# A two-layer graph kernel: right rows four to a PSUM bank, the output bias folded into the rows, and the self-loop score split between the attention loop and a block behind it

### Which function is being tuned?

```python
def _L1_gnn_ref(x, edge_index, edge_attr, W_l, b_l, W_r, b_r, W_e, att, bias):
    loop_sum = jax.ops.segment_sum(edge_attr, dst, num_segments=n)
    cnt = jax.ops.segment_sum(jnp.ones((src.shape[0],), x.dtype), dst, num_segments=n)
    loop_attr = loop_sum / jnp.maximum(cnt, 1.0)[:, None]
    ...
    x_l = (x @ W_l + b_l).reshape(n, H, C)
    x_r = (x @ W_r + b_r).reshape(n, H, C)
    e = (ea_f @ W_e).reshape(-1, H, C)
    s = jax.nn.leaky_relu(x_l[src_f] + x_r[dst_f] + e, negative_slope=NEG_SLOPE)
    alpha = jnp.einsum('ehc,hc->eh', s, att)
    amax = jax.ops.segment_max(alpha, dst_f, num_segments=n)
    ex = jnp.exp(alpha - amax[dst_f])
    denom = jax.ops.segment_sum(ex, dst_f, num_segments=n)
    alpha = ex / denom[dst_f]
    msg = x_l[src_f] * alpha[:, :, None]
    out = jax.ops.segment_sum(msg, dst_f, num_segments=n)
    return out.reshape(n, H * C) + bias
x = _layernorm(x + _L0_gnn_ref(x, edge_index, L0_gnn_W, L0_gnn_b), axis=-1)
x = _layernorm(x + _L1_gnn_ref(x, edge_index, edge_attr_128, ...), axis=-1)
```

### What does the change do?

- The edge means no longer pass through `nodes`. In `attend`, for 13 pairs of tiles, PE transposes two tiles of the edge sums into unused columns of the bank `ps_back` in the fifth step of a group of six, ACT copies them, PE multiplies them by `w_e` in the sixth, and ACT scales the product back into `attr_sum` and finishes x1 of the two tiles at the start of the next group.
- The right rows are made four to a PSUM bank, with one semaphore count for four. PE gets a 512-column matmul of zeros in every step of the main loop of `nodes`, where it had them in some steps.
- The output bias is added to the left bias and subtracted from the right one; x1 gets no bias.
- The loop scores leave `nodes`. Behind its last gather POOL adds left and right rows to the edge part, ACT (behind its own loop) makes the two parts of the leaky ReLU, POOL adds them and multiplies by `att`, and DVE (behind its own loop) reduces, chunk by chunk, all inside `attend`.
- `EARLY` goes from 5 to 1. The clearing of `message_sum` moves from DVE at the start of `attend` to POOL at the start of `nodes`. Some semaphores of `finish` are merged.

```diff
-EARLY = 5
+EARLY = 1
@@ nodes, vector
-                    step.inc(dve.tensor_copy(m.bias[:], ps_row[:, D:2 * D]))
-                    step.inc(dve.tensor_copy(b_lr[:], ps_row[:, 2 * D:4 * D].rearrange("p (s d) -> p s d", s=2)))
+                    link(dve.tensor_copy(b_lr[:], ps_row[:, 2 * D:4 * D].rearrange("p (s d) -> p s d", s=2)))
+                    step.inc(dve.tensor_tensor(b_lr[:, 0, :], b_lr[:, 0, :], ps_row[:, D:2 * D], ALU.add))
+                    link(dve.tensor_tensor(b_lr[:, 1, :], b_lr[:, 1, :], ps_row[:, D:2 * D], ALU.subtract))
...
+                if 0 <= i - LX - 1 < NT:
+                    store_left(i - LX - 1)
...
-                if 0 <= i - LX < NT:
-                    store_left(i - LX)
-            for n in range(NT):
-                dve.wait_ge(product, NT + n + 1)
-                dve.scalar_tensor_tensor(m.src_sum[:, n, 0:D], ps_p[n % 2][:, 0:D], rstd[:, side(n)], b_lr[:, 1, :],
-                                         ALU.mult, ALU.add).then_inc(added, 1)
-            dve.wait_ge(added, 2 * NT)
+            for q in range(0, NT, SIDE):
+                dve.wait_ge(product, NT + q // SIDE + 1)
+                for n in range(q, min(q + SIDE, NT)):
+                    right = ps_p[q // SIDE % 2][:, (n - q) * D:(n - q + 1) * D]
+                    last = dve.scalar_tensor_tensor(m.src_sum[:, n, 0:D], right, rstd[:, side(n)], b_lr[:, 1, :],
+                                                    ALU.mult, ALU.add)
+                last.then_inc(added, 1)
+            dve.wait_ge(added, NT + -(-NT // SIDE))
             dve.wait_ge(left_stored, NT)
-            for c in range(NCH):
-                s = square[:, chunk(c), :]
-                dve.wait_ge(squared, NT + (c + 1) * CH)
-                link(dve.tensor_tensor(s, s, m.x[:, chunk(c), :], ALU.add))
-                link(dve.tensor_tensor(s, s, m.src_sum[:, chunk(c), 0:D], ALU.add))
-                link(dve.scalar_tensor_tensor(s, s, SLOPE, s, ALU.mult, ALU.max))
-                link(dve.tensor_tensor(s, s, repeat(m.att[:], 1, CH), ALU.mult))
-                step.inc(dve.tensor_reduce(m.loop_score[:, chunk(c), :], ...))
-                dve.wait_ge(sqrt_done, NCH + (c + 1) * CH)
-                step.inc(dve.tensor_tensor(m.x1[:, chunk(c), :], m.x1[:, chunk(c), :], repeat(m.bias[:], 1, CH), ALU.add))
@@ nodes, tensor
-                elif k < LY:
+                if k < LX:
                     pe.matmul(ps_x[0][:], m.zeros[:, 0:P], m.zeros[:], start=True, stop=True)
                 else:
-                    pe.wait_ge(added, NT)
-                    pe.matmul(ps_p[0][:], m.zeros[:, 0:P], m.zeros[:], start=True, stop=True)
-                if k >= LX:
                     multiply_y(k - LX)
...
+                    pe.matmul(ps_row[:], m.zeros[:, 0:P], m.zeros[:], start=True, stop=True)
+            pe.wait_ge(added, NT)
+            for q in range(0, NT, SIDE):
+                if q >= 2 * SIDE:
+                    pe.wait_ge(added, NT + q // SIDE - 1)
+                for n in range(q, min(q + SIDE, NT)):
+                    mm = pe.matmul(ps_p[q // SIDE % 2][:, (n - q) * D:(n - q + 1) * D], y_t[:, n, :], w_c[:, 1, :],
+                                   start=True, stop=True)
+                mm.then_inc(product, 1)
@@ attend, gpsimd
             steps(pool, one_step)
+            pool.wait_ge(edge_taken, 2 * len(pairs))
+            for c in range(NT // CH):
+                some = slice(c * CH, (c + 1) * CH)
+                s = m.attr_sum[:, some, 0:D]
+                pool.tensor_tensor(s, s, m.x[:, some, :], ALU.add).then_inc(loop_step, 1)
+                pool.wait_ge(loop_step, 4 * c + 1)
+                pool.tensor_tensor(s, s, m.src_sum[:, some, 0:D], ALU.add).then_inc(loop_step, 1)
+                pool.wait_ge(loop_bent, 2 * (c + 1))
+                pool.tensor_tensor(s, bent_loop[:, 0], bent_loop[:, 1], ALU.add).then_inc(loop_step, 1)
+                pool.wait_ge(loop_step, 4 * c + 3)
+                pool.tensor_tensor(s, s, repeat(m.att[:], 1, CH), ALU.mult).then_inc(loop_step, 1)
@@ attend, scalar
+            def copy_edges(k):
+                act.wait_ge(edge_in_psum, 2 * k + 1)
+                n = len(pairs[k])
+                act.copy(edge_t[:, 0:n, :], ps_b[:, edge_cols:edge_cols + n * P].rearrange("p (n d) -> p n d", d=P)).then_inc(
+                    edge_taken, 1)
+
+            def scale_rows(k):
+                act.wait_ge(edge_in_psum, 2 * k + 2)
+                for i, n in enumerate(pairs[k]):
+                    act.activation(m.x1[:, n, :], m.x1[:, n, :], ACT.Identity, bias=m.shift[:, n:n + 1],
+                                   scale=m.rstd[:, n:n + 1])
+                    ins = act.activation(m.attr_sum[:, n, 0:D], ps_b[:, edge_cols + i * P:edge_cols + (i + 1) * P],
+                                         ACT.Identity, scale=m.degree[:, 1, n:n + 1])
+                ins.then_inc(edge_taken, 1)
...
+                if edge_pair(off, 5) is not None:
+                    copy_edges(edge_pair(off, 5))
+                if edge_pair(off - B, 0) is not None:
+                    scale_rows(edge_pair(off - B, 0))
...
             steps(act, one_step)
+            for c in range(NT // CH):
+                act.wait_ge(loop_step, 4 * c + 2)
+                s = m.attr_sum[:, c * CH:(c + 1) * CH, 0:D]
+                act.activation(bent_loop[:, 0], s, ACT.Copy, scale=SLOPE).then_inc(loop_bent, 1)
+                act.activation(bent_loop[:, 1], s, ACT.Relu, scale=1.0 - SLOPE).then_inc(loop_bent, 1)
@@ attend, vector
-            dve.memset(m.message_sum[:], 0.0).then_inc(preset, 1)
...
             steps(dve, one_step)
+            for c in range(NT // CH):
+                some = slice(c * CH, (c + 1) * CH)
+                dve.wait_ge(loop_step, 4 * c + 4)
+                dve.tensor_reduce(m.loop_score[:, some, :],
+                                  m.attr_sum[:, some, 0:D].rearrange("p n (h c) -> p n h c", h=H), AX.X, ALU.add)
@@ attend, tensor
+                k = edge_pair(off, 4)
+                if k is not None:
+                    pe.wait_ge(rescaled, grp)
+                    for i, n in enumerate(pairs[k]):
+                        mm = pe.transpose(ps_b[:, edge_cols + i * P:edge_cols + (i + 1) * P], m.attr_sum[:, n, 0:D], m.ident[:])
+                    mm.then_inc(edge_in_psum, 1)
+                k = edge_pair(off, 5)
+                if k is not None:
+                    pe.wait_ge(edge_taken, 2 * k + 1)
+                    for i, n in enumerate(pairs[k]):
+                        mm = pe.matmul(ps_b[:, edge_cols + i * P:edge_cols + (i + 1) * P], edge_t[:, i, :], m.w_e[:],
+                                       start=True, stop=True)
+                    mm.then_inc(edge_in_psum, 1)
```

More of the change, by code:

```diff
@@ L1136, in nodes @@
     NCH = NT // CH
-    LY, LX, LB = 7, 12, 2
+    LY, LX, SIDE = 7, 12, 4
     assert NCH * CH == NT
@@ L1149, in nodes @@
         mean_t = [sb(f"mean_t{b}", [P, P]) for b in range(4)]
-        edge_t = [sb(f"edge_mean_t{b}", [P, P]) for b in range(4)]
-        y_t = m.message_sum[:].rearrange("p n w -> p (n w)")[:, 0:NT * P].rearrange("p (n d) -> p n d", d=P)
-        square = sb("square", [P, NT, D])
+        y_t = sb("y_turned_rows", [P, NT, D])
         deviation = sb("deviation", [P, D])
-        minus_mean, var, rstd, shift = (sb(name, [P, NT]) for name in ("minus_mean", "var_n", "rstd_n", "shift_n"))
-        degree = sb("degree", [P, 2, NT])
+        minus_mean, var = (sb(name, [P, NT]) for name in ("minus_mean", "var_n"))
+        rstd, shift, degree = m.rstd, m.shift, m.degree
         w_c = sb("w_centered", [P, 2, D])
@@ L1165, in nodes @@
             sem("y_turned"), sem("y_copied"), sem("left_product"), sem("left_stored"))
+        cleared = sem("sums_cleared")
         squared, sqrt_done, table_out = sem("squared_n"), sem("sqrt_done"), sem("table_out")
@@ L1235, in _ @@
                     find_scale((i - LX) // CH)
-                if 0 <= i - LX < NT:
-                    store_left(i - LX)
-            for n in range(NT):
-                dve.wait_ge(product, NT + n + 1)
-                dve.scalar_tensor_tensor(m.src_sum[:, n, 0:D], ps_p[n % 2][:, 0:D], rstd[:, side(n)], b_lr[:, 1, :],
-                                         ALU.mult, ALU.add).then_inc(added, 1)
-            dve.wait_ge(added, 2 * NT)
-            dve.wait_ge(left_stored, NT)
-            for c in range(NCH):
-                s = square[:, chunk(c), :]
-                dve.wait_ge(squared, NT + (c + 1) * CH)
-                link(dve.tensor_tensor(s, s, m.x[:, chunk(c), :], ALU.add))
-                link(dve.tensor_tensor(s, s, m.src_sum[:, chunk(c), 0:D], ALU.add))
-                link(dve.scalar_tensor_tensor(s, s, SLOPE, s, ALU.mult, ALU.max))
-                link(dve.tensor_tensor(s, s, repeat(m.att[:], 1, CH), ALU.mult))
-                step.inc(dve.tensor_reduce(m.loop_score[:, chunk(c), :], s.rearrange("p n (h c) -> p n h c", h=g.H),
```

(54 more changed lines are left out.)

### Where does the old version spend its time?

How to read it: one execution, slowest core, us unless ns; L and a number is a source line. 1 busy time by engine, 2 the same in 40 slices (tenths; PEclk the granted TensorE clock), 3 DMA queues, 4 the chain that set the end, 5 groups by cost and what they waited for, 6 DMA issues and landing times. The chain is left out here.

```text
span 1364.4 us, 29632 instructions
## 1 busy us (share of the span) xinstructions
PE 1049.4 (77%) x7964; PEld 945.8 (69%) x7964; DVE 1093.9 (80%) x2241; ACT 829.1 (61%) x2354; POOL 909.6 (67%) x898
## 2 busy tenths in 40 slices
PE   6586798689779799767748888888888888788760
PEld 4375698588679688666637777777777777777640
DVE  8877797888888565556778898888888988988956
ACT  4260497389468777615747666666666666666416
POOL 0677777777777777730456777777777777777204
PEclk9696599989988999997858999999999999999975
DMA  2111334334433444411223333333333333333001
GB/s 70 37 49 51 102 109 112 112 96 118 114 95 102 123 134 134 133 54 57 64 61 102 101 102 101 101 100 100 97 100 98 97 99 100 100 99 88 22 1 47
DMA packets 154724, 122.10 MB, mean 89 GB/s; under 512 B 19931, under 2 KB 139960, under 8 KB 154568
## 3 DMA queue, kind: packets, MB, share of 16 engines
q1 hardware_dynamic: 126888, 63.47, 16.4%
q0 software_dynamic: 27680, 56.74, 15.0%
HBM read 116.90 MB, written 3.24 MB: 88 GB/s over the span
## 5 line engine op out<-in xcount | busy, mean ns | idle before, releaser
L492 POOL DMA_INDIRECT gathered<-in_x,row_idx x416 | 430.7, 1035 | 156.5 <-issue 124.7
L1499 POOL DMA_INDIRECT xl<-xl_rows,src_idx x429 | 436.6, 1018 | 146.3 <-issue 130.1
L1777 PE MATMUL ps_cs<-w_e,attr_t 128*125 128x128 f32 x904 | 181.4, 284 | 0.0
L1778 PE MATMUL ps_cs<-src_sum,onehot_ct 128*125 x904 | 181.0, 284 | 0.0
L503 ACT ACTIVATE apart<-column,dst_lo 125x128 f32<-125x128 f32 x452 | 143.9, 390 | 19.8 <-DVE dst_lo L873 15.2
L1041 PE MATMUL ps_g<-gathered,onehot_s 128*128 x1040 | 155.5, 297 | 0.0
L1512 ACT ACTIVATE apart<-column,dst_lo 125x128 f32<-125x128 f32 x452 | 144.2, 394 | 14.1 <-PEq L1139 14.1
L1041 PEld LDWEIGHTS ps_g<-gathered,onehot_s 128*128 128x128 f32 x1040 | 142.4, 212 | 4.9 <-issue 0.2
L1777 PEld LDWEIGHTS ps_cs<-w_e,attr_t 128*125 128x125 f32 x904 | 143.2, 199 | 0.0
L1778 PEld LDWEIGHTS ps_cs<-src_sum,onehot_ct 128*125 128x125 f32 x904 | 142.5, 198 | 0.0
L1523 ACT COPY attr_t<-ps_ce 128x500 f32<-128x500 f32 x113 | 64.9, 574 | 124.9 <-PE ps_ce L1739 124.9
(11 more groups left out here) (338 smaller groups left out, 2293.5 us busy)
## 6 DMA issues: line engine op xcount, KB each, us to landing
attr<-in_ea SPq DMA_DIRECT2D x452, 62.5 KB
attr_c<-in_ea SPq DMA_DIRECT2D x452, 62.5 KB
xl<-xl_rows,src_idx POOLq DMA_INDIRECT x449
gathered<-in_x,row_idx POOLq DMA_INDIRECT x416, 3.4
xl_rows<-x_nodes SPq DMA_DIRECT2D x5, 320.0 KB, 2.5
out<-x SPq DMA_DIRECT2D x4, 320.0 KB
out<-x SPq DMA_DIRECT2D x1, 256.0 KB
gathered<-in_src SPq DMA_DIRECT2D x1, 207.5 KB
```

Source lines behind the costliest of these rows:

```text
L492: pool.indirect_dma_start(out=rows[:, k % (RING_G * U), 0:P], out_offset=None, in_=a["x"], in_offset=bass.IndirectOffsetOnAxis(ap=row_idx[ ...
L1499: pool.indirect_dma_start(out=xl[off % RING][:, u, :], out_offset=None, in_=m.xl_rows, in_offset=bass.IndirectOffsetOnAxis(ap=m.src_idx[:, ...
L1777: pe.matmul(out, attr_t[off % 2][:, u, :], m.w_e[:], start=True, stop=False)
L1778: mm = pe.matmul(out, onehot_t[off % 2][:, u, :], m.src_sum[:, bass.ds(numbers_of["node", off][u], 1), 0:P], start=False, stop=True)
```

### How long did it take before?

| what | value |
| --- | --- |
| median of 3 runs (lowest, highest) | 1368.46 us (1368.22, 1373.43) |
| the profiled execution, its time and its span | 1366.2 us, 1364.4 us |
| busy share of the span: PE, PEld, DVE, ACT, POOL | 77%, 69%, 80%, 61%, 67% |
| `nodes` in the trace, first to last instruction | 616.8 to 699.3 us |
| end of the last DVE add in `attend` | 1325.4 us |
| between 800 and 1250 us (inside `attend`), busy of 450 us: PE, DVE, ACT, POOL | 371.8, 401.6, 290.7, 346.9 us |
| ACT copy of 128x500 f32 out of PSUM, mean of 113 | 574 ns |
| indirect gather in `attend`, mean of 429 and idle before them in all | 1018 ns, 146.3 us |

### What was predicted before the run?

VectorE was taken to bound the node block behind the left rows. Node block gain, late gathers, loop scores, insertions and clock: 1368.5 - 29.6 + 4.5 + 30.3 + 2 - 1 = 1374.7 us; predicted 1374.5 us, range 1361 to 1386 us.

### Did it help?

Slower: a run takes 2.8% more time than it did.

The changed kernel took 1411.03 us (median of 3 runs, 1407.92 to 1412.89) against 1368.46 us: the ratio is 1.0284, 95% interval 1.0241 to 1.0327. The change makes the kernel 2.8% slower. Its profiled execution took 1411.03 us with a span of 1409.2 us, 44.8 us more than the span before.

What follows compares the result with a forecast made beforehand.

Steps and rivals of the forecast that it cites:

- the right rows take about 8.6 us alone: Node block, behind the left rows: only 25 right rows remain on VectorE, at 0.345 us each, 8.6 us instead of 38.2.
- ScalarE reaches its leaky ReLU only behind its last loop instruction, and the chunks follow serially: Behind the attention loop: loop scores run as a serial chain GpSimd, ScalarE, GpSimd, five chunks at 7.5 us, adding 30.3 us.
- the first score sum comes 29.6 us earlier: Node block, behind the left rows: moving work out of VectorE's stretch takes about 29.6 us off the path.
- products of zeros in every step may hold the clock up and save 1 us: Node block: zero matmuls in every step may hold up PE's granted clock, -1 us.
- the 13 insertions into the attention loop meet idle time and cost 2 us: Attention loop: the 13 insertions meet idle time on ScalarE, with 2 us allowed.
- the late gathers cost 4.5 us: Start of the attention loop: 16 gathers move behind the node block's end; group 6 lands late and the delay stays, +4.5 us.
- the kernel might come out at 1361 us: Whole kernel, faster case: GpSimd operations of 1.2 us, gathers costing 2 us, clock saving 4 us in node block; chance 0.13.

### Why was the prediction wrong?

The forecast was 1374.5 us, between 1361 and 1386 us, as a gain in the node block that is nearly cancelled by the tail, the work behind the attention loop. The kernel took 1411.03 us. Two terms of the sum were right, the others were missing or too small.

The main cause: the loop scores, 24.7 us with the bias in the node block, became a serial chain behind the attention loop that takes 36.2 us of the span, 30.1 us of operations and 6.1 us more idle time at the block's end. Without them the kernel took 1366.4 us instead of 1411.0 us, a ratio of 0.997 (0.994 to 1.0) to the kernel before. The trace has it against a gain of 30.3 us in the node block, so what turns nearly a draw into 2.8% are the smaller costs: 11.4 us in the loop up to the last left row, and 6.3, 14.0 and 3.4 us at the start, in the middle and at the end of the attention loop.

- **That the right rows take about 8.6 us alone: right.** They took 7.2 us from first to last in one stretch, instead of 13.5 us, and the 24.7 us of loop scores and bias left the node block.
- **That ScalarE reaches its leaky ReLU only behind its last loop instruction, and the chunks follow serially: right.** The estimate was 30.3 us, the trace has 30.1 us, at 7.5 us a chunk. That it met so closely is partly luck: four operations of 1.4 us and a pair of 1.5 us, the terms it named, make 7.1 us and not 7.5; the trace reaches 7.5 us because GpSimd's operations took up to 1.53 us, with short gaps between them. The Trainium skill, "GPSIMD Engine Reference", section "Elementwise — side-by-side cycle accounting", puts a two-input GpSimd operation at about 2.6 cycles an element; for 640 elements at its 1.2 GHz that is an estimate of 1.39 us. This trace has 1.40 to 1.54 us.
- **That the first score sum comes 29.6 us earlier: wrong, it came 13.9 us earlier.** The step that failed was to take the node loop up to the last left row as unchanged, even as 1 us faster by the added products of zeros. The diff stores each left row one step later. TensorE's product of left rows in step k then waits for a store that VectorE makes behind the sum of the same step, and that sum waits for TensorE's product of the same step. Before, that sum waited for a product of TensorE's step k-1. The loop becomes a closed chain within a step, TensorE pauses in each, and in this trace its granted clock stayed at 0.50 for 25 us (1.2 of 2.4 GHz): 55.6 instead of 44.2 us. With the early store put back alone the loop took 41.4 us at a granted clock of 1.00 and the kernel 1395.7 us, a ratio of 1.0175 to the kernel before; the late store alone in the kernel before gave a loop of 49.5 us and cost 0.49% (0.1% to 0.88%). The two parts can be told apart by the trace of the kernel without the loop scores, whose loop is the same code: its clock stayed at 1.00 and the loop took 47.7 us. So in single traces the closed chain is worth 6.3 us at the full clock, and the low clock 7.9 us on top. With the clock low, each product of zeros added 0.42 us to a step (2.62 against 2.20 us). In this trace 3.1 us more were lost ahead of the node block, where the code is the same, and 1.9 us from the block's end to the first sum.
- **That products of zeros in every step may hold the clock up and save 1 us: not so with the late store, and possible without it.** In three of the four traces with both, the clock fell to 0.50 all the same. With the early store and the zeros it was 1.00 from 641 to 661 us, where the kernel before had 0.61 to 0.84, and the loop took 41.4 against 44.2 us, in one trace of each.
- **That the 13 insertions into the attention loop meet idle time and cost 2 us: wrong.** VectorE's wait for the score rows went from 0.92 to 1.8 us in most groups of six steps, and a group from 31.9 to about 32.8 us. The reading of ScalarE's idle time missed what comes between: TensorE needs 3.8 us for a fast step and VectorE 3.9 us, so TensorE's 0.45 us for the edge products, and ScalarE's four scalings ahead of the next one-hot matrix, push the score rows back at once. With the insertions removed the span of the loop fell by 9.1 us, and the kernel's ratio to the one before from 1.0284 to 1.0207 (1.0153 to 1.0261).
- **That the late gathers cost 4.5 us: nearly right, mis-sized.** The first six steps took 6.3 us longer in this trace, and 5.7 to 6.5 us longer in the five variants that keep the late gathers. No run starts the gathers early again.
- **Not in the sum at all: 3.4 us where GpSimd's first two additions overlap VectorE's loop, and 6.1 us of idle time behind GpSimd's last.** With the same work on VectorE in the same place the idle time was 0.31 us, the last four sums took 24.1 instead of 27.1 us, the tail 20.8 instead of 30.1 us, and the kernel 1389.3 us, a ratio of 1.0119.
- **That the kernel might come out at 1361 us: wrongly added.** The three terms named for it, some 4 us off GpSimd's operations, 2.5 us off the late gathers and 3 us off the node block, make about 1365 us. All three went the other way: GpSimd's operations took 1.40 to 1.54 us, the gathers cost 6.3 us and the node loop 11.4 us.

Some 5 us more in the middle of the attention loop need no cause in the change: with the attention loop untouched and only the left rows stored late, the middle took 548.1 us, against 540.1 us in the trace of the kernel before and 544.7 us with the insertions removed. In two of the groups that are long without the insertions the granted clock fell to 0.83 and 0.85, but why some groups are long and others not stays open. What holds up the end of the block for 6.4 us can't be seen in these traces either; shown is only that it goes when GpSimd and ScalarE have no part in the tail.

### What carries over to other kernels?

When an operation is moved by one step of a software pipeline, follow every semaphore that it raises to its waiter and count in which step that waiter stands: slack of one step that becomes zero closes a chain, and TensorE may then lose its clock as well, as in five of the six traces here with the late store. Work moved behind a loop is worth its serial length across all the engines that hand it on, from the moment the last of them leaves the loop; on a single engine it can be shorter than spread over three. Idle time on one engine is no room for an insertion if the engine next to it has only a tenth of a microsecond of slack in a step.

### What did the runs show of the hardware?

Small VectorE operations stretched to the length of a GpSimd operation when GpSimd started its elementwise work under VectorE's loop. From the timeline of the changed kernel:

```profile
1281.00 0.23 DVE L1621 TENSOR_TENSOR carry_in<-ps_rows,link 1x92 f32<-1x92 f32 x1
...
1281.16 1.53 DVE L1624 TENSOR_TENSOR carry_in<-held,link 1x4 f32<-1x4 f32 x1
1281.20 1.46 POOL L1488 TENSOR_TENSOR attr_sum<-attr_sum,x_nodes 128x640 f32<-128x640 f32 x1
...
1282.62 0.23 DVE L1627 TENSOR_TENSOR carry_in<-ps_rows,link 1x92 f32<-1x92 f32 x1
...
1282.75 1.54 POOL L1490 TENSOR_TENSOR attr_sum<-attr_sum,src_sum 128x640 f32<-128x640 f32 x1
1282.79 1.65 DVE L1630 TENSOR_TENSOR seam_row<-column,dst_lo 1x128 f32<-1x128 f32 x1
```

An addition of 1x4 took 1.53 us, where it took 0.14 us before, and a comparison of 1x128 took 1.65 instead of 0.27 us. The two operations of 0.23 us beside them began before GpSimd's first addition and at the end of it, and kept their length. The Trainium skill, "SBUF — State Buffer", section "SBUF: two separate sides", says that VectorE and GpSimd share one port pair under an exclusive lock for a whole instruction, and that a VectorE operation with two SBUF inputs takes it against a GpSimd operation that reads SBUF. This trace agrees: both stretched operations have two SBUF inputs, and both lasted about as long as GpSimd's, although the row of the first begins 0.04 us before GpSimd's. An addition with one input in PSUM was spared. It lies wholly within GpSimd's first operation of the tail, 1330.16 to 1331.69 us, and took the 0.72 us that it takes alone:

```profile
1330.92 0.72 DVE L1718 TENSOR_TENSOR message_sum<-message_sum,ps_m 128x544 f32 x1 [1.00 <-PE ps_m L1825]
```

As the stretched VectorE work lay on the loop's chain, the size of the small operation gave no protection: the last four score sums took 3.4 us longer.

Operations with a single SBUF input were stretched too, where the change lets GpSimd clear `message_sum` at the start of `nodes`:

```profile
619.91 3.27 POOL L1300 MEMSET message_sum<- 128x3808 f32 x1 [22.96 <-POOLq L306]
620.09 3.13 DVE L1212 TENSOR_SCALAR degree<-src_sum 128x25 f32<-128x25 f32 x1
```

It took 0.12 us before. Here little hung on it: the first sum of the block came 3.77 instead of 3.15 us behind VectorE's first instruction, 0.6 us of the 11.4 us lost there.

The other surprise is the clock in the node loop. With the closed chain of the changed kernel TensorE was still busy for 3.6 to 3.9 of every 5 us by the profile, and the granted clock stayed at 0.50; with the chain open it was busy for 3.1 to 4.3 of 5 us at 1.00. Busy time at the low clock says little, because the same products take longer there. The closed chain doesn't always bring the clock down: it fell to 0.50 between 636 and 651 us in five of the six traces with the late store, and in the sixth, that of the kernel without the loop scores, it stayed at 1.00 with TensorE busy for 2.5 to 3.4 of 5 us over the same stretch. What decides between the two these traces don't show.
